# Mamba stage on TensorE: decay sums of two head groups made together on 32 rows each, cumulative sums kept twice

## What was changed

`da` holds the steps of the decay four times instead of twice, so `cum` and `less` hold 64 rows: the 32 rows as before and the same again below them. `pick`, and so `sel`, repeats its pattern four times, and the column of signs `keep_both` covers 64 rows. A step EL now makes both head groups of a chunk in two banks: group 0 reads rows 0 to 31, group 1 rows 32 to 63, and the small matmuls of the two groups alternate. A step ET makes two banks likewise. In the list, four steps EL stand for eight; groups 5 and 7 come ahead of ST 0 and ST 1.

```diff
-        for out in (self.pick[:, :], self.keep_x, self.keep_w):
+        for out in (self.pick[:, :], self.keep_x, self.keep_both):
...
+        for group in range(2):
+            pool.wait_ge(self.s_keep, group + 1)
+            keep_w = self.keep_both[group * 2 * E2:(group + 1) * 2 * E2, :]
+            pool.affine_select(out=keep_w, in_=keep_w, compare_op=ALU.is_ge, fill=-1.0,
+                               base=E2 - 1, pattern=[[0, 1]], channel_multiplier=-1).then_inc(self.s_keep, 1)
+        pool.wait_ge(self.s_keep, 3)
+        for copy in range(1, 4):
+            pool.wait_ge(self.s_pick, copy)
+            pool.affine_select(out=self.pick[:, :], in_=self.pick[:, :], compare_op=ALU.not_equal, fill=1.0,
+                               base=-copy * E2, pattern=[[-1, E2]], channel_multiplier=1).then_inc(self.s_pick, 1)
...
             yield "EL", 0
+            yield "BC", 0
             yield "EL", 1
-            yield "BC", 0
-            yield "EL", 2
-            yield "EL", 3
             yield "G", 0
             yield "WL", 0
-            yield "EL", 4
+            yield "EL", 2
             yield "ST", 0
             yield "M", 0
-            yield "EL", 5
-            yield "EL", 6
+            yield "EL", 3
             yield "ST", 1
             yield "M", 1
             yield "FOLD", 0
             yield "FOLD", 1
-            yield "EL", 7
-            for f in range(KI):
+            for f in range(KI // 2):
                 yield "ET", f
...
-                    for copy in range(2):
+                    for copy in range(4):
                         ins = dve.scalar_tensor_tensor(da[:, :, copy, 0:H1], d, -1.0,
...
-                    dve.scalar_tensor_tensor(cum[0:2 * E2, :], da_hi[:, :], keep_da[:, 0:1], cum_bank[0:2 * E2, :],
+                    dve.scalar_tensor_tensor(cum[0:4 * E2, :], da_hi[:, :], keep_da[:, 0:1], cum_bank[0:4 * E2, :],
...
                 if what == "EL":
-                    out = claim(pe, "el", t)
+                    outs = [claim(pe, "el", 2 * t + g) for g in range(2)]
...
-                    pe.matmul(out[:, :], ident_r[:, :], never[:, :].unsqueeze(1).broadcast_to([P, HEADS, P]),
-                              start=True, stop=False, skip_group_check=True)
+                    for out in outs:
+                        pe.matmul(out[:, :], ident_r[:, :], never[:, :].unsqueeze(1).broadcast_to([P, HEADS, P]),
+                                  start=True, stop=False, skip_group_check=True)
...
                     for i in range(HEADS):
-                        pe.matmul(out[:, i * P:(i + 1) * P], sel[:, heads_.start + i, :], cum[:, tokens],
-                                  start=False, stop=False, skip_group_check=True)
+                        for g, out in enumerate(outs):
+                            pe.matmul(out[:, i * P:(i + 1) * P], sel[rows_of(g), g * HEADS + i, :], cum[rows_of(g), tok],
+                                      start=False, stop=False, skip_group_check=True)
                     pe.wait_ge(sems["less"], 1)
-                    ins = pe.matmul(out[:, :], less[:, tokens], sel[:, heads_, :].rearrange("p h l -> p (h l)"),
-                                    start=False, stop=True, skip_group_check=True)
-                    ins.then_inc(sems["el_full"], 1)
+                    for g, out in enumerate(outs):
+                        spread = sel[rows_of(g), g * HEADS:(g + 1) * HEADS, :].rearrange("p h l -> p (h l)")
+                        pe.matmul(out[:, :], less[rows_of(g), tok], spread, start=False, stop=True,
+                                  skip_group_check=True).then_inc(sems["el_full"], 1)
                 if what == "ET":
-                    pe.matmul(claim(pe, "et", t)[:, :], sel_f[:, 2 * t:2 * t + 2, :].rearrange("p a d -> p (a d)"),
-                              cum[:, :], start=True, stop=True).then_inc(sems["et_full"], 1)
+                    outs = [claim(pe, "et", 2 * t + g) for g in range(2)]
+                    for g, out in enumerate(outs):
+                        at_t = 2 * (2 * t + g)
+                        pe.matmul(out[:, :], sel_f[rows_of(g), at_t:at_t + 2, :].rearrange("p a d -> p (a d)"),
+                                  cum[rows_of(g), :], start=True, stop=True).then_inc(sems["et_full"], 1)
```

More of the change, by code:

```diff
@@ L280, in __init__ @@
         keep = c.sb("keep", [P, 2])
-        self.keep_x, self.keep_w = keep[:, 0:1], keep[0:2 * E2, 1:2]
+        self.keep_x, self.keep_w, self.keep_both = keep[:, 0:1], keep[0:2 * E2, 1:2], keep[0:4 * E2, 1:2]
         self.bias = c.sb("route_bias", [P, E2])
@@ L299, in build @@
                            base=LAT - 1, pattern=[[0, 1]], channel_multiplier=-1).then_inc(self.s_keep, 1)
[L300 to L304, removed]
+        for group in range(2):
[8 more added lines that the diff above has]
+                               base=-copy * E2, pattern=[[-1, E2]], channel_multiplier=1).then_inc(self.s_pick, 1)
     def spread(self, act):
-        act.wait_ge(self.s_pick, 2)
+        act.wait_ge(self.s_pick, 4)
         act.activation(self.sel[:, :, :], self.pick[:, :].unsqueeze(2).broadcast_to([P, E2, P]), ACT.Copy)\
@@ L1657, in mamba @@
         le, gt, ones = (c.sb(name, [P, P]) for name in ("le", "gt", "ones"))
-        keep_da, sel = route_const.keep_w, route_const.sel
+        keep_da, sel = route_const.keep_both, route_const.sel
         sel_f = c.sb("sel_f", [P, H1, D1], F32R)
@@ L1672, in mamba @@
         dt = c.sb("dt", [P, NT, H1])
-        da_hi = c.sb("da_hi", [2 * E2, TOK], F32R)
+        da_hi = c.sb("da_hi", [4 * E2, TOK], F32R)
         cum, less = c.sb("cum", [P, TOK], F32R), c.sb("less_cum", [P, TOK], F32R)
@@ L1680, in mamba @@
         dts = last[:, 0:6 * NT * H1].rearrange("p (i t h) -> p i t h", i=6, t=NT)
-        da = last[:, 2 * P:2 * P + NT * 2 * E2].rearrange("p (t a e) -> p t a e", t=NT, a=2)
+        da = last[:, 2 * P:2 * P + NT * 4 * E2].rearrange("p (t a e) -> p t a e", t=NT, a=4)
         junk = last[:, 4 * P:5 * P]
@@ L1775, in mamba @@
                 "BC": [(("bT",), "bT", 1), (("cT",), "cT", 1)],
-                "EL": [(("el", t), "el", t + 1)],
-                "ET": [(("et", t), "et", t + 1)],
+                "EL": [(("el", 2 * t + g), "el", 2 * t + g + 1) for g in range(2)],
+                "ET": [(("et", 2 * t + g), "et", 2 * t + g + 1) for g in range(2)],
                 "ST": [(("st", t), "st", t + 1)] * (t < NT - 1),
@@ L1818, in mamba, with rows_of @@
         HEADS = H1 // 2
-        def group(n):
-            return n // 2, slice(n % 2 * HEADS, (n % 2 + 1) * HEADS)
+        def rows_of(g):
+            return slice(g * 2 * E2, (g + 1) * 2 * E2)
         @block.sync
@@ L1966, in _ @@
                     act.wait_ge(sems["da_turned"], 1)
-                    act.activation(da_hi[:, :], cum_bank[0:2 * E2, :], ACT.Copy).then_inc(sems["da_hi"], 1)
+                    act.activation(da_hi[:, :], cum_bank[0:4 * E2, :], ACT.Copy).then_inc(sems["da_hi"], 1)
                     act.wait_ge(sems["bc_rstd"], 1)
@@ L1995, in _ @@
                 if what == "EL":
[L1996 to L2000, removed]
+                    for g in range(2):
+                        n = 2 * t + g
+                        act.wait_ge(sems["el_full"], n + 1)
+                        act.activation(el[:, t, g * HEADS:(g + 1) * HEADS, :],
+                                       bank_of("el", n)[:, :].rearrange("p (h l) -> p h l", h=HEADS), ACT.Exp)\
+                           .then_inc(sems["el"], 1)
                 if what == "ET":
-                    act.wait_ge(sems["et_full"], t + 1)
-                    act.activation(et[:, t, :], bank_of("et", t)[:, :], ACT.Exp).then_inc(sems["et"], 1)
+                    for n in (2 * t, 2 * t + 1):
+                        act.wait_ge(sems["et_full"], n + 1)
+                        act.activation(et[:, n, :], bank_of("et", n)[:, :], ACT.Exp).then_inc(sems["et"], 1)
                 if what == "Y":
@@ L2107, in _ @@
                 if what == "DA":
-                    dve.wait_ge(route_const.s_keep, 2)
+                    dve.wait_ge(route_const.s_keep, 3)
                     dve.wait_ge(sems["da_hi"], 1)
-                    dve.scalar_tensor_tensor(cum[0:2 * E2, :], da_hi[:, :], keep_da[:, 0:1], cum_bank[0:2 * E2, :],
+                    dve.scalar_tensor_tensor(cum[0:4 * E2, :], da_hi[:, :], keep_da[:, 0:1], cum_bank[0:4 * E2, :],
                                              ALU.mult, ALU.add).then_inc(sems["cum"], 1)
@@ L2198, in _ @@
                     for t_ in range(NT):
-                        ins = pe.matmul(out[0:2 * E2, t_ * P:(t_ + 1) * P],
+                        ins = pe.matmul(out[0:4 * E2, t_ * P:(t_ + 1) * P],
                                         da[:, t_, :, :].rearrange("p a h -> p (a h)"), le[:, :],
@@ L2223, in _ @@
                     pe.wait_ge(route_const.s_sel, 1)
                     pe.wait_ge(sems["cum"], 1)
-                    chunk, heads_ = group(t)
```

(6 more changed lines are left out.)

## The computation

```python
dt_proc = jax.nn.softplus(dt + dt_bias)
A = -jnp.exp(A_log)
dA = dt_proc * A
# ssd_chunked(x, dA, B, C, chunk)
L = jnp.exp(segsum(A))                  # segsum[i,j] = sum A[j+1..i], -inf above the diagonal
Y_diag = jnp.einsum('bclhn,bcshn,bhcls,bcshp->bclhp', C, B, L, x)
A_cumsum = jnp.cumsum(A, axis=-1)
decay_states = jnp.exp(A_cumsum[..., -1:] - A_cumsum)
states = jnp.einsum('bclhn,bhcl,bclhp->bchpn', B, decay_states, x)
...
Y_off = jnp.einsum('bclhn,bchpn,bhcl->bclhp', C, new_states, jnp.exp(A_cumsum))
y = Y_diag + Y_off + x * D
y = y * jax.nn.silu(z)
return u + jnp.einsum('bse,de->bsd', y, out_proj_w)
```

## Baseline

| what | us |
|---|---|
| time, median of 3 | 249.84 |
| the profiled execution: its time | 250.52 |
| the profiled execution: span of the slowest core (others 247.2 to 248.3) | 248.8 |
| PE busy (share of the span) | 229.1 (92%) |
| DVE busy | 169.2 (68%) |
| ACT busy | 155.7 (63%) |
| POOL busy | 134.6 (54%) |

### One profiled run, no edit

One profiled execution on the slowest core, in us unless ns is written; L12 is line 12 of the kernel. 1 busy time (PEld: TensorE's weight loads), 2 busy tenths in 40 slices (PEclk: granted clock), 3 DMA queues, 4 the chain that ended last, 5 costly groups with the idle time before them and its releaser, 6 DMA issues.

```text
span 248.8 us, 4330 instructions; the slowest of 8 cores (247.2 to 248.8 us)
## 1 busy us (share of the span) xinstructions
PE 229.1 (92%) x1532; PEld 188.7 (76%) x1532; DVE 169.2 (68%) x362; ACT 155.7 (63%) x307; POOL 134.6 (54%) x172
## 2 busy tenths in 40 slices
PE   7799999997899999999898999989999699999992
PEld 7788878886576576667586554668999599999991
DVE  3686389778678888877475332482548876775785
ACT  6556877535636887875257988846786176468430
POOL 5125573636508777767850545576655265785502
PEclk9999999999999999999999999999999979999998
DMA  6898200000000000007994000000006333360001
GB/s 140 256 335 281 79 1 3 0 3 0 0 3 0 1 0 0 1 3 207 314 326 169 0 0 3 1 3 0 1 3 253 120 137 111 142 256 0 3 1 42
DMA packets 3333, 19.88 MB, mean 80 GB/s; under 512 B 1008, under 2 KB 1264, under 8 KB 2032
## 3 DMA queue, kind: packets, MB, share of 16 engines
q1 hardware_dynamic: 3312, 19.61, 23.5%
HBM read 19.34 MB, written 0.26 MB: 79 GB/s over the span
## 4 chain that ended last, share of the span: by engine, by line
PE 57%; DVE 17%; ACT 13%; issue 5%; POOL 4%; DMA 3%; SPq 0%; POOLq 0%; ACTq 0%; DVEq 0%
PE ffn_bank L83 8%; PE ffn_bank L85 7%; PE ffn_bank L84 7%; PE attn_bank L83 5%; PE attn_bank L85 4%; PE attn_bank L84 4%; PE attn_bank L1212 3%; PE attn_bank L1194 3%; DMA attn_staged<-w 3%; ACT ffn_h_hi L1420 2%; ACT ffn_relu L1406 2%; PE attn_bank L96 2%; DVE ffn_pair L508 2%; ACT ffn_square L1410 1%; DVE ffn_relu L1497 1%
## 5 line engine op out<-in xcount | busy, mean ns | idle before, releaser
L85 PE MATMUL ffn_bank<-ffn_xT_hi,all_w_lo 128*128 128x256 f32 (+2 forms) x136 | 39.6, 291 | 0.0
L324 POOL TENSOR_TENSOR all_w_lo<-all_w,third_w_hi 128x512 fp32r<-128x512 f32 x16 | 22.5, 1438 | 14.7 <-ACT third_w_hi L320 14.7
L324 POOL TENSOR_TENSOR all_w_lo<-all_w,ffn_w_hi 128x512 fp32r<-128x512 f32 x16 | 22.1, 1410 | 13.2 <-ACT ffn_w_hi L320 13.2
L459 ACT ACTIVATE ffn_h_hi<-ffn_h 128x512 fp32r<-128x512 f32 x15 | 9.5, 632 | 27.2 <-DVE ffn_h L553 27.2
L85 PEld LDWEIGHTS ffn_bank<-ffn_xT_hi,all_w_lo 128*128 128x128 f32 (+1 forms) x136 | 26.1, 192 | 0.6
L1369 POOL TENSOR_TENSOR ffn_h_lo<-ffn_h,ffn_h_hi 128x512 fp32r<-128x512 f32 x14 | 18.1, 1295 | 6.6 <-ACT ffn_h_hi L1420 6.6
L83 PE MATMUL ffn_bank<-ffn_xT_hi,ffn_w_hi 128*128 128x256 f32 x64 | 18.9, 296 | 2.3 <-DVE ffn_h L553 2.3
L964 POOL TENSOR_TENSOR attn_at<-attn_at,attn_tri 128x256 f32<-128x256 f32 (+1 forms) x12 | 10.9, 916 | 17.4 <-ACT attn_at L1023 17.4
L84 PE MATMUL ffn_bank<-ffn_xT_lo,ffn_w_hi 128*128 128x256 f32 x64 | 18.7, 292 | 0.0
L556 DVE TENSOR_TENSOR ffn_h_lo<-ffn_h,ffn_h_hi 128x512 fp32r<-128x512 f32 x15 | 11.2, 745 | 10.5 <-ACT ffn_h_hi L459 10.5
L83 PE MATMUL ffn_bank<-ffn_xT_hi,third_w_hi 128*128 128x256 f32 x64 | 18.0, 281 | 0.0
(11 more groups left out here) (387 smaller groups left out, 763.6 us busy)
## 6 DMA issues: line engine op xcount, KB each, us to landing
all_w<-w SPq DMA_DIRECT2D x8, 1536.0 KB, 8.4
all_w<-w SPq DMA_DIRECT2D x1, 3216.0 KB, 19.4
attn_staged<-w SPq DMA_DIRECT2D x3, 512.0 KB, 8.6
all_w<-w SPq DMA_DIRECT2D x1, 1024.0 KB, 21.0
all_x<-x SPq DMA_DIRECT2D x2, 256.0 KB, 3.3
attn_staged<-w SPq DMA_DIRECT2D x1, 280.0 KB, 6.8
out<-all_x SPq DMA_DIRECT2D x2, 128.0 KB, 1.8
all_carry<-carry SPq DMA_DIRECT2D x1, 0.5 KB, 10.5
```

The costliest lines, as they stand in the source:

```text
L85: return pe.matmul(out, w_lo, x_hi, start=False, stop=stop, skip_group_check=True)
L324: return eng.tensor_tensor(self.lo[:, at, cols], self.staged[:, at, cols], self.hi[e % len(self.hi)][:, cols], ALU.subtract)
```

## Timing with the edit

New time over old: 1.0079, so slower.

The changed kernel takes 252.1 us (median of 6 runs, 251.46 to 252.21) against 249.84 us; the ratio is 1.0079, with an interval of 1.0061 to 1.0097. It is slower by 0.8%, outside the predicted range. In the later session of the experiments the kernel before itself took 249.93 to 250.5 us in seven of its fast executions and 251.45 to 253.57 us in the other seven, in which at least one core had a mean granted clock of 0.984 or less, at a place that no trace shows; that widens the intervals there.

The account below looks back on a forecast made before the run. TensorE was taken to bound the kernel from 12.2 to 43.7 us; of about 3.2 us off it, VectorE's run starting 1.3 us earlier plus a 0.25 us wait gave 1.5 us, so 248.5 us, range 247.4 to 250.1.

Parts of the forecast that it names:

- row groups overlap: In the EL and ET steps on TensorE: matmuls on different row groups run at once, inferred from half-width column matmuls.
- TensorE would need about 3.2 us less: EL and ET steps before the first output product: four pairs of EL groups give 2.7 us, ET half of 0.93.
- the forecast 0.68: Each pair of EL groups on TensorE: sheds four spreading matmuls, 0.40 us, and one subtraction, 0.28 us; the masks stay.
- the four matmuls ET: ET step on TensorE: was to give half of its 0.93 us.
- VectorE's unbroken run of work: VectorE from the state update at 32.61 us almost to the gating product at 43.68 us: begins about 1.3 us earlier.
- the best case: VectorE's second state update: 8 cheaper EL groups ahead against 7, 2.7 less 0.92 us, so 1.8 us earlier at best.
- VectorE limits what reaches the end: Before the first gating product VectorE works almost without a gap, so its earlier start counts, not all of TensorE's saving.
- the wait of 0.25 us on TensorE: VectorE's wait for TensorE before the first gating product: 0.25 us, added to the run's 1.3 us.
- Together the run begins about 1.3 us earlier, and with the 0.25 us the gating product 1.5 us: VectorE up to the first gating product: the run begins 1.3 us earlier, the product comes 1.5 us earlier.
- the chunks of output follow in the same order: Output chunks after the first gating product: follow in the same order and should keep the 1.5 us.
- The way named to the other side: Row groups don't overlap, state updates come one EL group (0.92 us) later, about 250.5 us; chance of slower overall 0.13.

## Review

### Why the prediction was wrong

The main cause is GpSimd. The change made TensorE faster, and so ScalarE started to split the next layer's weights earlier. GpSimd's half of that split, in operations of 1.3 to 1.5 us, then ran beside two small VectorE operations (0.16 and 0.42 us in the kernel before) that stand ahead of the gating product, VectorE's multiplication of the first chunk's output by its gate, on which the layer hangs; they took 1.24 and 1.45 us. With GpSimd held back until VectorE had passed that point, and nothing else altered, the changed kernel took 248.83 us, 0.52% less than the kernel before, instead of 252.1.

The slower time is made up of two parts. The gating product came 1.5 us later than in the kernel before; 0.8 us of that was won back, as the operation that makes the low part of its result (y_lo) no longer ran beside GpSimd and took 0.69 instead of 1.47 us. That leaves 0.7 us. TensorE meanwhile waited 2.2 us, and on the cores on which its clock fell to half behind that wait (five of eight in the profiled execution), it cost 1.6 us more. Together that is 2.3 us, as measured (252.1 against 249.84). With the wait filled by eight idle matmuls, the clock stayed at 1.00 on all eight profiled cores and the layer took 0.7 us longer than in the kernel before; the median time of that run, 251.2 us with a wide interval, doesn't settle the division by itself.

Point by point:

- That row groups overlap was right. The matmuls that spread the sums of two groups took 0.59 us against 0.80 one after the other, and two subtractions 0.28 us, the price of one. The Trainium skill says the same (TensorE: Matmul & The Clock Gate, Part 3): matmuls in different row groups run concurrently. This trace agrees for the subtractions and in part for the spreads.
- That TensorE would need about 3.2 us less was mis-sized: the z projection, which follows the changed steps, came 1.25 us earlier. A pair of groups fell from 1.83 to 1.34 us, 0.49 us rather than the forecast 0.68, since the spreads overlap only in part; the four matmuls ET fell from 0.93 to 0.66 us (from 31.79 us to the start of the next work at 32.45), not to half; and the full-size work after each run of 32-row matmuls became longer, the transposes of B and C from 0.87 to 1.03 us, the product C B^T from 0.89 to 1.09 us and the state updates from 0.86 to 1.05 and 1.07 us. The sum had no term for that.
- That VectorE's unbroken run of work, from the second state update to the gating product, would begin 1.3 us earlier was mis-sized for the same reasons. Counted from the first projection, the second state update came 0.3 us earlier (20.08 against 20.38 us), where 1.8 us had been the best case: the eight groups ahead of it took 5.4 us against 6.4 us for seven before, and the longer full-size work took back 0.8 of that 1.1 us. That VectorE limits what reaches the end did hold: with GpSimd held back, the gating product came 0.6 us earlier than in the kernel before, by this 0.3 us and the wait of 0.25 us on TensorE that went.
- The step that failed, and turned the sign, is "Together the run begins about 1.3 us earlier, and with the 0.25 us the gating product 1.5 us". It took VectorE's run as a chain of fixed durations. The run did begin earlier, by 0.3 us, but from the second state update to the gating product it took 12.85 us instead of 11.07, and the gating product came 1.5 us later. The durations hung on GpSimd, whose start was tied to TensorE through ScalarE. The profile before showed it: y_lo took 1.47 us there against 0.68 us a chunk later, beside GpSimd's split. The Trainium skill says of the SBUF ports that VectorE and GpSimd share (SBUF — State Buffer, section "SBUF: two separate sides") that the pair is "an exclusive lock, not a bandwidth split": whichever starts first takes it for its whole instruction, a GpSimd operation or one of VectorE in a 2-port mode or, against a GpSimd operation that reads SBUF, with two SBUF inputs, and the other fully blocks. The trace agrees: the small operations end at 43.34 and 44.82 us, behind the ends of GpSimd's two at 43.30 and 44.54 us, while the gating product, with one input in a PSUM bank, kept its 0.69 us beside GpSimd in the kernel before.
- That the chunks of output follow in the same order and keep what was won held where the clock held: from the first output projection to the next layer's first product passed 21.74 us on the three cores that kept it, against 21.75 us in the kernel before. It failed on the five whose clock fell to 1.2 GHz, with 23.33 us. That a longer wait on TensorE could cost its clock was not in the prediction.
- The way named to the other side, row groups that don't overlap and a time of 250.5 us, did not happen. The slower end came by a way that the prediction did not name.
- With GpSimd held back, the layer gained 1.4 us (56.11 to 54.71 us), close to the forecast 1.5 us, but that is a coincidence: 0.6 us of it is the earlier gating product and 0.8 us the y_lo that GpSimd no longer slows. With GpSimd held back in the kernel before as well, that kernel took 249.83 us beside the 248.83 us of the changed one, and its next layer began 0.9 us later: this is what the 32-row groups are worth once GpSimd is out of the way.

### What to carry to other kernels

Before a change makes one engine earlier, follow what that engine releases on the others, down to GpSimd: here GpSimd operations of 1.5 and 1.3 us that landed beside two small VectorE operations on the critical path cost 1.1 and 1.0 us, once for each such operation, and one wait moved them away. An operation in the profile that takes twice its usual time beside GpSimd, as y_lo did with 1.47 us, is a sign of a collision already there, and it can move when anything upstream does. When TensorE gets ahead of the engine that limits it, look at how long it then waits and at the granted clock behind that wait on all cores, as one core of eight sets the time.

### What the runs showed that was not expected

A wait of 2.16 to 2.19 us on TensorE, straight after dense work at 2.4 GHz, was followed by a clock of 1.2 GHz on five of eight cores and by no change on three, in the same execution and with the same program. On the five it cost 1.6 us: 256-column matmuls started 0.21 us apart instead of 0.12 until the clock came back. What decides which core falls stays open.

Two operations of VectorE in a row were both held by two of GpSimd in a row: the first ended at 43.34 us, GpSimd's second had begun at 43.27 us, and VectorE's second, a copy of one row, ended at 44.82 us. With GpSimd held back the copy took 0.41 us.

Full-size fp32 matmuls straight after 32-row ones took about 0.2 us longer as a group (C B^T 1.09 against 0.89 us, a state update 1.05 against 0.86). No run took this apart; what causes it stays open.
